# Issuing the attention matmuls one base chunk earlier in TensorE's slot, with VectorE's mask and low part ahead of the additions

## The chip, the cores and the metric

The kernel runs on one core of one Trainium2 chip. The metric is the device time of one execution in microseconds (us). Times are compared between kernels that run on the same chip, in rounds; the profile is that of one execution.

## The reference, cut to what matters

The input `x` has 64 samples of 64 channels and 1024 positions, in float32. One layer of attention by autocorrelation and one feed-forward layer with adapters follow each other, each added to its input:

```python
def attn(a):                                   # a: (64, 64, 1024)
    f = rfft(a); corr = irfft(f * conj(f))     # autocorrelation of each row
    weights, delay = top_k(corr, 6)            # int(log(1024)) = 6
    w = softmax(weights)
    return sum_k w[k] * roll(a, -delay[k])

a = (x @ B[id].T) @ A[id].T                    # rank 16, one adapter per sample
x = x + attn(a)
z = mix_w[id2].T @ x                           # 64 x 64 over the channels of a sample
out = z @ W_base.T + b_base + lora(z)          # lora: 8 experts of rank 16, the best 2 by a router, x 2.0
x = x + out
```

The first delay is zero, and the others come in pairs that mirror each other, so that five rolled copies of a row and the row itself are summed.

## The kernel before, in words

**Tiles and slots.** Two samples make a tile of 128 rows by 1024 columns; there are 32 tiles. Each engine has a program of its own, and in all of them the work runs in slots. In slot `s` the attention's matmuls of tile `s` run beside the feed-forward of tile `t = s - 3`; `m = s - 2` is the tile whose attention is being finished, and `last = s - 1` the one before the current tile. Tiles 0 to 2 are written out by hand as a prologue; the loop `slots(slot, FILL)` begins with slot 3. Slots 32 to 34 have no attention. `u = s % 4` is the place of the tile in a group of 8 samples; in the slots of `u` 0, 2 and 3 the adapters of the next group are prepared (transposes, folds and a spectrum), until slot 27.

**TensorE in a slot** (`slot` in `tensor`). First `project` (router and adapter columns, line 661) and `x_transposed` (eight transposes of the row, line 596). Then eight chunks `base(t, c)`, each of six matmuls 128x512 on line 522 (high and low parts), which make up most of the slot. Between chunks stand the attention's steps, in fixed order: `b_times_x` (line 606), `bx_repeated` (line 612), `spectrum` (line 619) and `adapter_out` (line 626). After chunk 5 comes `h_transposed` (line 666), after chunk 7 `experts` (line 522 again), then `mixed(m)` (line 650) and `correlation(s)` (line 522 on `c_ps`). An engine works strictly in the order of its program, so a step whose semaphore is late holds all that stands behind it.

**What each step waits for.** `b_times_x` needs both halves of the transposed row, copied out of PSUM by ScalarE (line 870). `bx_repeated` needs VectorE's `bx_masked` (line 1140). `spectrum` needs VectorE's `stack_low` (line 1040, `s_t`), which needs ScalarE's `stack_high` (line 877), which needs `bx_repeated`. `adapter_out` needs ScalarE's square of the spectrum (line 888). The same square releases `powers` on GpSimd (lines 1315 to 1323), whose result goes through ScalarE (`eo_hi`, line 909) and VectorE (`eo_low`, line 1040, `eo_lo`) into `correlation`. `experts` needs VectorE's low part of the transposed adapter rows (line 1040, `ht_lo`).

**VectorE in a slot** runs `top_delays(last)`, the first half of `router(t, 0)`, the additions `add_rolled(m, 3)` and `add_rolled(m, 4)` with `bx_masked(s)` and `stack_low(s)` between them, the second half of the router, `weights` and `add_y` of `last` (line 1091), `add_rolled(last, 0)`, `(last, 1)`, `ht_lo`, `add_rolled(last, 2)`, `eo_low`, the addition of the output (line 1206) and `mixed_low`. Each `add_rolled` (line 1099, 128x1024) adds a rolled copy that a gather has brought.

**GpSimd in a slot** issues the gathers 0 to 2 of `last` (indirect DMAs, line 1296), runs `powers(s)`, and issues the gathers 3 and 4. There are three buffers for rolled copies, so gather 1 of `last` waits for the end of `add_rolled(m, 3)`, gather 2 for that of `add_rolled(m, 4)`, gather 3 for `add_rolled(last, 0)` and gather 4 for `add_rolled(last, 1)`. In slot 3 GpSimd then adds the bias to tile 0 (line 1280).

**DMA.** The SyncE queue stores a tile once its output has been added, and behind that store it loads the next mix matrices, adapters and rows. ScalarE's queue writes `y` twice to memory (line 901), behind its copy `ht_hi` of the transposed adapter rows (line 954), which waits for `h_transposed`; the gathers read from there.

Of the kernel before, what the change touches and what calls it, by code (L numbers as in the profile page):

```python
# [140 lines left out]
def tiles(nc, v):  # L141
# [6 lines left out]
    with ExitStack() as ctx:  # L148
# [212 lines left out]
        def has(t):  # L361
            return 0 <= t < NT
# [153 lines left out]
        def _(pe):  # L516
# [20 lines left out]
            def fold_transposed(g):  # L537
                pe.wait_ge(f3, 5 * g + 5)
                transposed(x_ps, [fold3[:, j, :] for j in range(4)] +
                           [fold2[:, 2 + j // 2, (j % 2) * P:(j % 2 + 1) * P] for j in range(4)]).then_inc(ft_ps, 1)  # L540
# [58 lines left out]
            def b_times_x(s, u, i):  # L599
                if u == 0:  # L600
                    pe.wait_ge(bt_out, i + 1)
                for c in range(KC):
                    if c % 4 == 0:
                        pe.wait_ge(xt_out, 2 * s + 1 + c // 4)
                    q = c % BG
                    last = pe.matmul(bx_ps[q * TR:(q + 1) * TR, :], bt[:, c, u * TR:(u + 1) * TR], xt[:, c, :],  # L606
                                     start=c < BG, stop=c >= KC - BG)
                last.then_inc(bx_mm, 1)

            def bx_repeated(s):  # L610
                pe.wait_ge(bx_out, s + 1)
                pe.matmul(s_ps, repeat, bx, start=True, stop=True).then_inc(s_mm, 1)  # L612

            def spectrum(s, u, i):
                pe.wait_ge(adapter_in[u % 2], adapter_loads(u, i))
                pe.wait_ge(s_lo, s + 1)
                pe.wait_ge(xt_out, 2 * s + 2)
                for c in range(KC):
                    last = pe.matmul(t_ps[:, c * P:(c + 1) * P], adapter[u % 2][:, L + c * P:L + (c + 1) * P],  # L619
                                     s_t[:, :], start=True, stop=True)  # L620
                last.then_inc(spec_mm, 1)
# [85 lines left out]
            def slot(s, u, i):  # L707
                t, m, g = s - LAG, s - LAG + 1, i + 1
                attn, ffn, prep = has_attn(s), has(t), has_group(g)
                if ffn:  # L710
                    project(t)
                if attn:
                    x_transposed(s, 0)
                    x_transposed(s, 1)
                for c in range(KC):
                    if ffn:
                        base(t, c)
                    if c == 0 and u == 2 and prep:
                        if ffn:
                            pe.wait_ge(x2_l, 2 * t + 2)  # L720
                        fold_transposed(g)
                    if c == 1 and attn:
                        b_times_x(s, u, i)
                    if c == 2 and attn:
                        bx_repeated(s)
                    if c == 2 and u == 0 and prep:
                        if ffn:
                            pe.wait_ge(x2_l, 2 * t + 2)
                        a_transposed(g)
                    if c == 3 and attn:  # L730
                        spectrum(s, u, i)
                    if c == 3 and u == 2 and prep:
                        a_spectrum(g, False)
                    if c == 4 and attn:
                        adapter_out(s, u)
                    if c == 4 and u == 2 and prep:
                        a_spectrum(g, True)
                    if c == 4 and u == 3 and prep:
                        b_transposed(g)
                    if c == 5 and ffn:  # L740
                        h_transposed(t)
                if ffn:
                    experts(t)
                if has(m):
                    if prep and u == 0:
                        pe.wait_ge(at_out, 2 * g + 2)
                    if prep and u == 2:
                        pe.wait_ge(g_h, 2 * g + 2)
                        pe.wait_ge(g_lo_sp, g + 1)
                    if prep and u == 3:  # L750
                        pe.wait_ge(bt_out, g + 1)
                    mixed(m)
                if attn:
                    correlation(s)
# [283 lines left out]
        def _(dve):  # L1038
# [63 lines left out]
            def router(t, half):  # L1102

                n = [RS * t + 4 * half]

                def step(ins, wait=True):
                    ins.then_inc(r_step, 1)
                    n[0] = n[0] + 1
                    if wait:
                        dve.wait_ge(r_step, n[0])  # L1110

                if half == 0:
                    dve.wait_ge(h_mm, t + 1)
                    if t > 0:
                        dve.wait_ge(hc_out, t)
                    step(dve.max(rval[:, :], h_ps[:, P:HW]), False)
                    dve.wait_ge(r_step, n[0])
                    step(dve.max_index(ridx[:, :], rval[:, :], h_ps[:, P:HW]), False)
                    step(dve.tensor_scalar(rneg[:, :], rval[:, 0:1], -1.0, None, ALU.mult), True)
                    step(dve.tensor_copy(ridx_f[:, :], ridx[:, 0:2]), False)  # L1120
                    return
                dve.wait_ge(rexp_out, t + 1)
                step(dve.reciprocal(rinv[:, :], rsum[:, :]))
                step(dve.tensor_scalar(rp[:, :], rex[:, :], rinv[:, :], LORA_SCALE, ALU.mult, ALU.mult))
                step(dve.tensor_scalar(comb[:, 0, :], iota8, ridx_f[:, 0:1], rp[:, 0:1], ALU.is_equal, ALU.mult),
                     False)
                step(dve.tensor_scalar(comb[:, 1, :], iota8, ridx_f[:, 1:2], rp[:, 1:2], ALU.is_equal, ALU.mult))
                step(dve.tensor_tensor(combine[:, :], comb[:, 0, :], comb[:, 1, :], ALU.add))

                dve.tensor_tensor(hc.rearrange("p (e r) -> p e r", e=E),  # L1130
                                  h_ps[:, 0:P].rearrange("p (e r) -> p e r", e=E),
                                  combine[:, :].unsqueeze(2).broadcast_to([P, E, R]), ALU.mult
                                  ).then_inc(hc_out, 1)

            def bx_masked(s):

                dve.wait_ge(bx_mm, s + 1)
                if s > 0:
                    dve.wait_ge(eo_l, s)
                dve.tensor_tensor(bx, bx_ps, mask, ALU.mult).then_inc(bx_out, 1)  # L1140

            def stack_low(s):
                dve.wait_ge(s_hi, s + 1)
                low(s_t[2 * TR:STK, :], s_ps[2 * TR:STK, :], s_t[2 * TR:STK, :]).then_inc(s_lo, 1)
# [24 lines left out]
            def slot(s, u, i):  # L1169
                t, m, last, g = s - LAG, s - LAG + 1, s - 1, i + 1  # L1170
                attn = has_attn(s)
                if has(last):
                    top_delays(last, last % 2)
                if has(t):
                    router(t, 0)
                if has(m):
                    add_rolled(m, 3)
                if attn:
                    bx_masked(s)
                if has(m):  # L1180
                    add_rolled(m, 4)
                if attn:
                    stack_low(s)
                if has(t):
                    router(t, 1)
                if has(last):
                    weights(last)
                    add_y(last)
                if has(last):
                    add_rolled(last, 0)  # L1190
                    if u == 2 and has_group(g):
                        spectrum_low(g)
                    add_rolled(last, 1)
                if has(t):
                    dve.wait_ge(ht_h, t + 1)
                    low(ht_lo[:, :], ht_ps, ht_hi[:, :]).then_inc(ht_l, 1)
                if has(last):
                    add_rolled(last, 2)
                if attn:
                    eo_low(s)  # L1200
                if has(t):
                    rows = row[t % NROW]
                    dve.wait_ge(out_mm, t + 1)
                    if t == 0:
                        dve.wait_ge(biased, 1)
                    dve.tensor_tensor(rows[:, :], o_ps[:, :], rows[:, :], ALU.add).then_inc(out_add, 1)  # L1206
                if has(m):
                    mixed_low(m)
# [165 lines left out]
```

## Time and profile before

| | |
|---|---|
| median of 3 runs | 815.74 us (814.56 to 817.09) |
| the profiled execution | 816.4 us, of which the traced span is 814.5 us |
| TensorE busy | 766.9 us, 94% of the span |
| VectorE busy | 595.7 us, 73% |
| GpSimd busy | 408.0 us, 50% |
| ScalarE busy | 364.6 us, 45% |

Busy time of TensorE is modelled: matmuls follow one another before the earlier one has ended, so a gap of one or two tenths of a microsecond can stand between two starts while the engine counts as busy. What sits in a slot is read from the starts of its groups.

### The profile page before, as it was taken

Reading aid. Unit: us, or ns where it says so; the run is one execution under the profiler, and the core shown is the slowest. Engines: PE = TensorE matmul, PEld = TensorE weight load, DVE = VectorE, ACT = ScalarE, POOL = GpSimd, SP = SyncE. Lnnn points to the kernel's source line nnn. Section 1 sums busy time; section 2 is a strip of 40 time slices with the busy share of each in tenths; the row PEclk is TensorE's granted clock in tenths of the full one; section 3 lists DMA queues with packets and bytes.
Section 4 is the critical chain, followed back from the end, with each engine's and each line's share of the span. In section 5 each row is a group of like instructions: output and inputs, shape, how many; then the busy total and the mean of one; then the engine's idle time right before and its main releaser. Section 6 shows DMA issues by size and latency. Waiting matters only on the chain.

```text
span 814.5 us, 14450 instructions
## 1 busy us (share of the span) xinstructions
PE 766.9 (94%) x4828; PEld 652.4 (80%) x4828; DVE 595.7 (73%) x1397; ACT 364.6 (45%) x655; POOL 408.0 (50%) x446
## 2 busy tenths in 40 slices
PE   1956699999999999999999999999999999999997
PEld 1745687888888888888887888888888888888886
DVE  2256787887878778887877778787878778778842
ACT  3465335444554445444553445444554444444311
POOL 0113475565567554665566554665567554444410
PEclk9876799999999999999999999999999999999999
DMA  7859677888888988888878787888977978886621
GB/s 184 249 155 276 220 249 238 254 257 240 258 250 260 259 272 244 260 249 227 284 238 275 229 284 232 267 251 227 284 248 251 263 242 273 254 246 203 204 81 52
DMA packets 65661, 193.20 MB, mean 237 GB/s; under 512 B 13548, under 2 KB 23180, under 8 KB 62612
## 3 DMA queue, kind: packets, MB, share of 16 engines
q0 software_dynamic: 23040, 83.90, 35.6%
q1 hardware_dynamic: 31988, 72.93, 30.8%
q10 hardware_dynamic: 10560, 35.47, 11.2%
q8 instruction: 38, 0.62, 0.3%
q14 instruction: 35, 0.29, 0.1%
HBM read 117.55 MB, written 50.33 MB: 206 GB/s over the span
## 4 chain that ended last, share of the span: by engine, by line
PE 74%; DVE 10%; DMA 7%; ACT 3%; issue 2%; POOL 1%; SPq 1%; ACTq 0%; DVEq 0%; POOLq 0%
PE o_ps L522 40%; PE h_ps L661 6%; PE x_ps L650 5%; PE c_ps L522 5%; DMA rolled<-y_d,off 4%; PE x_ps L547 4%; PE t_ps L596 3%; PE t_ps L619 2%; PE x_ps L529 2%; DVE row L1099 2%; PE t_ps L606 2%; DMA y_d<-y 2%; PE t_ps L626 1%; DVE row L1091 1%; DMA row<-in_L_cond_B 1%
## 5 line engine op out<-in xcount | busy, mean ns | idle before, releaser
L1296 POOL DMA_INDIRECT rolled<-y_d,off x160 | 169.5, 1060 | 251.2 <-DVE row L1099 139.4
L1099 DVE SCALAR_TENSOR_TENSOR row<-rolled,weight,row 128x1024 f32<-128x1024 f32 x160 | 216.3, 1352 | 23.8 <-DMA rolled<-y_d,off 19.5
L522 PE MATMUL o_ps<-wt_hi,x_hi 128*128 128x512 f32 x512 | 217.2, 424 | 0.9 <-ACT o_ps L915 0.6
L522 PE MATMUL o_ps<-wt_lo,x_hi 128*128 128x512 f32 x512 | 202.5, 395 | 0.0
L522 PE MATMUL o_ps<-wt_hi,x_lo 128*128 128x512 f32 x512 | 202.5, 395 | 0.0
L522 PEld LDWEIGHTS o_ps<-wt_hi,x_hi 128*128 128x128 f32 x512 | 96.5, 188 | 25.9 <-issue 5.8
L522 PEld LDWEIGHTS o_ps<-wt_hi,x_lo 128*128 128x128 f32 x512 | 96.2, 188 | 23.1
L522 PEld LDWEIGHTS o_ps<-wt_lo,x_hi 128*128 128x128 f32 x512 | 96.8, 189 | 15.7
L1315 POOL TENSOR_TENSOR eo<-turn 1x128 f32<-1x128 f32 x32 | 24.6, 769 | 109.2 <-ACT turn L888 109.1
L1319 POOL TENSOR_TENSOR turn<-turn 128x256 f32<-128x256 f32 x64 | 69.5, 1105 | 2.6
L661 PE MATMUL h_ps<-aw,turn 128*128 128x136 f32 x512 | 66.0, 283 | 0.0
L650 PEld LDWEIGHTS x_ps<-mix,row 128*128 128x128 f32 x512 | 62.0, 192 | 2.7
L661 PEld LDWEIGHTS h_ps<-aw,turn 128*128 128x128 f32 x512 | 63.3, 194 | 0.1
L650 PE MATMUL x_ps<-mix,row 128*128 128x128 f32 x512 | 62.3, 275 | 0.0
L888 ACT ACTIVATE turn<-t_ps 128x1024 f32<-128x1024 f32 x32 | 32.8, 1026 | 64.8 <-PE t_ps L619 62.9
L870 ACT ACTIVATE turn<-t_ps 128x512 f32<-128x512 f32 x64 | 34.9, 595 | 56.1 <-PE t_ps L596 56.1
L920 ACT ACTIVATE turn<-x_ps 128x512 f32<-128x512 f32 x64 | 38.5, 602 | 43.4 <-PE x_ps L650 43.3
L1040 DVE TENSOR_TENSOR eo_lo<-eo,eo_hi 128x640 fp32r<-128x640 f32 x32 | 26.3, 822 | 38.7 <-ACT eo_hi L909 38.7
L1040 DVE TENSOR_TENSOR x_lo<-x_ps,x_hi 128x512 fp32r<-128x512 f32 x64 | 43.1, 688 | 15.1 <-ACT x_hi L922 14.7
L895 ACT ACTIVATE y<-t_ps 128x1024 f32<-128x1024 f32 x32 | 33.3, 1040 | 32.4 <-PE t_ps L626 29.4
L877 ACT ACTIVATE s_t<-t_ps 96x128 fp32r<-96x128 f32 x32 | 8.8, 275 | 85.7 <-PE t_ps L612 83.7
L1206 DVE TENSOR_TENSOR row<-o_ps,row 128x1024 f32<-128x1024 f32 x32 | 39.0, 1219 | 10.8 <-PE o_ps L522 7.5
(167 smaller groups left out, 1446.1 us busy)
## 6 DMA issues: line engine op xcount, KB each, us to landing
y_d<-y ACTq DMA_DIRECT2D x64, 512.0 KB, 3.8
row<-in_x SPq DMA_DIRECT2D x32, 512.0 KB, 7.6
out<-row SPq DMA_DIRECT2D x32, 512.0 KB, 6.2
adapter<-g_hi SPq DMA_DIRECT2D x62, 256.0 KB
adapter<-g_lo SPq DMA_DIRECT2D x31, 256.0 KB
r<-in_L_cond_A SPq DMA_DIRECT2D x60, 64.0 KB, 3.9
r<-in_L_cond_B SPq DMA_DIRECT2D x56, 64.0 KB
rolled<-y_d,off POOLq DMA_INDIRECT x160, 7.2
```

The costliest lines, as they stand in the source:

```text
L522: last = pe.matmul(dst, a, b, start=start and n == 0, stop=stop and n == len(todo) - 1, skip_group_check=seeded_dst)
L650: last = pe.matmul(x_ps[:, c * P:(c + 1) * P], row[t % NROW][:, c * P:(c + 1) * P], mix[t % NMIX][:, :], start=True, stop=True)
L661: last = pe.matmul(h_ps[:, 0:HW], x2[:, c, :], aw[:, c, :], start=c == 0, stop=c == KC - 1)
L870: act.activation(xt[:, 4 * h:4 * h + 4, :].rearrange("p k c -> p (k c)"), t_ps[:, h * 512:(h + 1) * 512], ACT.Copy).then_inc(xt_out, 1)
L888: act.activation(turn[:, :], t_ps[:, :], ACT.Square).then_inc(sq_out, 1)
L895: act.activation(y[:, :], t_ps[:, :], ACT.Copy).then_inc(y_out, 1)
L920: act.activation(x2[:, 4 * h:4 * h + 4, :].rearrange("p k r -> p (k r)"), x_ps[:, h * 512:(h + 1) * 512], ACT.Copy).then_inc(x2_f, 1)
L1040: return dve.tensor_tensor(dst, src, hi.bitcast(F32), ALU.subtract)
L1099: dve.scalar_tensor_tensor(rows[:, :], from_buffer[:, :], weight[:, n:n + 1], rows[:, :], ALU.mult, ALU.add).then_inc(sum_step, 1)
L1206: dve.tensor_tensor(rows[:, :], o_ps[:, :], rows[:, :], ALU.add).then_inc(out_add, 1)
L1296: pool.indirect_dma_start(out=rolled[at % RB][:, :], out_offset=None, in_=y2_d[u], in_offset=bass.IndirectOffsetOnAxis(ap=off[s % 2][:, n: ...
L1319: step(pool.tensor_tensor(pw[a], pw[a], sq[:, a, 1, :, :].rearrange("p h r -> p (h r)"), ALU.add), a == 1)
```

## The change

On TensorE each of the four attention steps stands one base chunk earlier: `b_times_x` behind chunk 0, `bx_repeated` behind chunk 1, `spectrum` behind chunk 2, `adapter_out` behind chunk 3. The transposes `a_transposed` of the slots with `u = 0` go from behind chunk 2 to behind chunk 3, ahead of `adapter_out`. On VectorE `bx_masked` goes ahead of `add_rolled(m, 3)`, and `stack_low` ahead of `add_rolled(m, 4)`. Only the loop's slots change; the prologue stays.

```diff
                         fold_transposed(g)
+                    if c == 0 and attn:
+                        b_times_x(s, u, i)
                     if c == 1 and attn:
-                        b_times_x(s, u, i)
+                        bx_repeated(s)
                     if c == 2 and attn:
-                        bx_repeated(s)
-                    if c == 2 and u == 0 and prep:
+                        spectrum(s, u, i)
+                    if c == 3 and u == 0 and prep:
                         if ffn:
                             pe.wait_ge(x2_l, 2 * t + 2)
                         a_transposed(g)
-                    if c == 3 and attn:
-                        spectrum(s, u, i)
                     if c == 3 and u == 2 and prep:
                         a_spectrum(g, False)
-                    if c == 4 and attn:
+                    if c == 3 and attn:
                         adapter_out(s, u)
...
                     router(t, 0)
+                if attn:
+                    bx_masked(s)
                 if has(m):
                     add_rolled(m, 3)
                 if attn:
-                    bx_masked(s)
+                    stack_low(s)
                 if has(m):
                     add_rolled(m, 4)
-                if attn:
-                    stack_low(s)
                 if has(t):
                     router(t, 1)
```

## Rows read from the trace of the kernel before

**Rows 1.** The page: busy time by engine, and the chain's shares by engine.
```profile
PE 766.9 (94%) x4828; PEld 652.4 (80%) x4828; DVE 595.7 (73%) x1397; ACT 364.6 (45%) x655; POOL 408.0 (50%) x446
...
PE 74%; DVE 10%; DMA 7%; ACT 3%; issue 2%; POOL 1%; SPq 1%; ACTq 0%; DVEq 0%; POOLq 0%
```

**Rows 2.** Waits of the whole span: waiter, releaser: us in total, times, longest.
```profile
PEld o_ps L522 <- DVE ht_lo L1040: 4.4, 5, 1.6
...
PEld t_ps L612 <- DVE eo L1140: 2.6, 3, 1.0
...
PE o_ps L522 <- DVE ht_lo L1040: 2.1, 4, 1.2
```

**Rows 3.** TensorE in slot 13: timeline (start, us, line, tiles), last the chain's chunk.
```profile
336.70 0.64 PE L606 MATMUL t_ps<-turn,bt 128*32 128x128 f32 x16
...
338.78 0.38 PE L612 MATMUL t_ps<-eo,const 128*96 128x128 f32 x2
...
340.41 1.01 PE L619 MATMUL t_ps<-s_t,adapter 96*128 96x128 f32 x8
...
339.16 1.41 PE o_ps L522 x6
```

**Rows 4.** TensorE's timeline around the correlation in slots 5, 11 and 31.
```profile
166.22 1.95 PE L650 MATMUL x_ps<-mix,row 128*128 128x128 f32 x16
168.13 0.36 PE L522 MATMUL c_ps<-back_hi,eo_hi 128*128 128x256 f32 x1
...
305.17 1.95 PE L650 MATMUL x_ps<-mix,row 128*128 128x128 f32 x16
306.87 0.36 PE L522 MATMUL c_ps<-back_hi,eo_hi 128*128 128x256 f32 x1
...
757.33 1.95 PE L650 MATMUL x_ps<-mix,row 128*128 128x128 f32 x16
759.24 0.36 PE L522 MATMUL c_ps<-back_hi,eo_hi 128*128 128x256 f32 x1
```

**Rows 5.** ScalarE's timeline in slot 13.
```profile
333.55 1.09 ACT L870 ACTIVATE turn<-t_ps 128x512 f32<-128x512 f32 x2 [2.18 <-PE t_ps L596]
...
339.20 0.27 ACT L877 ACTIVATE s_t<-t_ps 96x128 fp32r<-96x128 f32 x1 [3.10 <-PE t_ps L612]
```

**Rows 6.** VectorE's timeline in slot 13.
```profile
335.79 1.28 DVE L1099 SCALAR_TENSOR_TENSOR row<-rolled,weight,row 128x1024 f32<-128x1024 f32 x1
337.41 0.29 DVE L1140 TENSOR_TENSOR eo<-t_ps,const 128x128 f32<-128x128 f32 x1 [0.34 <-PE t_ps L606]
337.62 1.28 DVE L1099 SCALAR_TENSOR_TENSOR row<-rolled,weight,row 128x1024 f32<-128x1024 f32 x1
339.50 0.29 DVE L1040 TENSOR_TENSOR s_t<-t_ps,s_t 32x128 fp32r<-32x128 f32 x1 [0.61 <-ACT s_t L877]
...
349.81 0.82 DVE L1040 TENSOR_TENSOR eo_lo<-eo,eo_hi 128x640 fp32r<-128x640 f32 x1 [2.10 <-ACT eo_hi L909]
```

**Rows 7.** GpSimd: first of `powers` in slot 13; line 1323's ns min/median/max.
```profile
342.56 0.71 POOL L1315 TENSOR_TENSOR eo<-turn 1x128 f32<-1x128 f32 x1 [2.45 <-ACT turn L888]
...
L1323 POOL TENSOR_TENSOR eo<-turn x32: 722/737/1722, 40.3 to 756.7; 128x256 f32<-128x256 f32 x32
```

**Rows 8.** Two stretches of slot 13: engines' busy us, granted clock, DMA share, GB/s.
```profile
331.06:344.50 13.44, 13.44 (x90) 11.21 (x89) 11.67 (x37) 4.52 (x10) 6.26 (x9) 1.00 0.96 298
...
348.50:350.00 1.50, 1.50 (x14) 1.41 (x12) 0.19 (x1) 0.76 (x2) 1.35 (x2) 1.00 0.00 0
```

**Rows 9.** Slot 17: the second addition on VectorE, the first expert matmul on TensorE.
```profile
438.48 1.30 DVE L1099 SCALAR_TENSOR_TENSOR row<-rolled,weight,row 128x1024 f32<-128x1024 f32 x1 [2.91 <-DMA rolled<-y_d,off]
...
440.03 0.51 PE L522 MATMUL o_ps<-bs_hi,ht_hi 128*128 128x512 f32 x1 [1.19 <-DVE ht_lo L1040]
```

**Rows 10.** Slots 3 and 4: the output's addition on VectorE, the repetition on TensorE.
```profile
124.86 1.23 DVE L1206 TENSOR_TENSOR row<-o_ps,row 128x1024 f32<-128x1024 f32 x1 [3.34 <-POOL row L1280]
...
133.08 0.46 PE L612 MATMUL t_ps<-eo,const 128*96 128x128 f32 x2 [0.57 <-DVE eo L1140]
```

## The prediction

> **What bounds the kernel now.** I read the page first. TensorE is busy for 94% of the span, and it holds 74% of the chain that ended last, VectorE 10% and DMA 7% [rows 1]. Most of the span is therefore TensorE's own issue, which the change leaves as it is: the same matmuls, in another order. What can be won in the loop is TensorE's waits alone, so I read those next, and then the starts of its groups, because gaps below some 0.3 us don't show as idle there.
>
> Three kinds of gap stand in the loop's part of the trace.
>
> (a) Ahead of the correlation. In slot 11 its first matmul starts 1.70 us behind the first of the mix before it (306.87 less 305.17); in slots 5 and 31 it is 1.91 us [rows 4]. Ten slots show such a surplus of 0.2 to 0.35 us over 1.70; worked out from the starts, they make 2.5 us. The reader sees why on VectorE: it sat idle for 2.10 us until ScalarE's `eo_hi`, so that `eo_lo` ended only at 350.63 [rows 6].
>
> (b) Ahead of the experts, behind VectorE's `ht_lo`: five waits. TensorE sat idle for 2.1 us ahead of four of them and its weight loads for 4.4 us ahead of all five [rows 2]; by the starts the loss is 3.1 us. The largest, 1.4 us, is in slot 17, where the second rolled addition stood 2.91 us waiting for its gather and held `ht_lo` behind it [rows 9].
>
> (c) Slot 4, the second of the loop: 0.6 us ahead of chunk 0 and 0.7 us ahead of `bx_repeated`. VectorE is late there, since the output's addition in slot 3 waited 3.34 us for GpSimd's bias [rows 10]. Of (b), 0.8 us is in this slot too.
>
> That is (2.5 + 3.1 + 1.3) = 6.9 us in all. The prologue's waits aren't touched.
>
> **The change, part by part.** Times are those of slot 13, a slot without preparation.
>
> *`b_times_x` one chunk up.* A chunk of six matmuls takes 1.41 us in the chain, so one chunk up it starts at 336.70 - 1.41 = 335.29 [rows 3]. ScalarE's two copies of the row end at 334.64 [rows 5]: 0.6 us in hand. Cost nothing; the cover is chunk 0 alone, and a copy late by more than 0.6 us would be paid one for one.
>
> *The mask.* `b_times_x` ends at 335.29 + 0.64 = 335.93. VectorE comes free of the router at 335.79, where the addition starts today [rows 6]; the mask goes first, at about 336.00 (0.07 us behind, as today), and ends at 336.29. `bx_repeated` is due at 338.78 - 1.41 = 337.37 [rows 3]: 1.1 us in hand. Without the new order on VectorE the addition's 1.28 us would stand in between, and some 0.3 us would be lost in each slot; the two halves of the edit belong together.
>
> *`add_rolled(m, 3)` and the low part.* The addition now runs at about 336.20 to 337.48, 0.4 us later than before. ScalarE's stack follows `bx_repeated` by 0.42 us, and it idled 3.10 us for it [rows 5], so it is free at 337.37: 337.79 to 338.06. VectorE, free since 337.48, takes the low part at 338.09 to 338.38. `spectrum` is due at 340.41 - 1.41 = 339.00: 0.6 us in hand, as now. `add_rolled(m, 4)` starts at 338.30 in place of 337.62, 0.7 us later. All that VectorE has behind it moves 0.3 us earlier, as the idle 0.34 and 0.61 us shrink [rows 6].
>
> *Square, adapter.* The distance from `spectrum` to `adapter_out` stays one chunk, so the square stays covered. With `u = 0` the moved `a_transposed` lies in that distance in place of ahead of `spectrum`; there the square comes some 2.2 us earlier (its eight transposes take 0.8), not 1.41. Its copies on ScalarE then stand ahead of the copy of `y`, which still ends earlier than now.
>
> *What `y` gains: nothing.* Its two stores stand behind `ht_hi`, which waits for `h_transposed` behind chunk 5, and that stays. The same holds for gather 0, which hangs on the correlation's top delays.
>
> *`powers`.* GpSimd idled 2.45 us for the square [rows 7]; 1.41 earlier leaves 1.04 us, more than the 0.7 by which gather 2 ends later. So `powers` starts 1.41 us earlier. Its five operations then lie beside other instructions of VectorE. Line 1323 now has VectorE idle beside it: 0.737 us in the median, 1.722 at most [rows 7]; moved up, it meets the last addition. I bound the end's gain by 1.41 us (nothing is longer) and 0.4 us (line 1323 takes 1.72 in place of 0.74), and take 1.0 us. The Trainium skill has a rule that speaks against the change here: by SBUF — State Buffer, section on the two sides, GpSimd and a VectorE operation with two operands in SBUF take one pair of ports in turn, the second blocked until the first has ended. The rows fit it in their two levels; by it I would give the lower gain, 0.4 us, and the sum would be 0.3 us less.
>
> *What the earlier end is worth.* `eo_lo` must come 0.2 to 0.35 us earlier to empty (a), and gets 0.4 at least: 2.4 of 2.5 us come back. Gathers 3 and 4 and the output's addition, and behind it the store and the loads of the SyncE queue, all start about 1 us earlier. That matters for (b): from its start to 344.50 slot 13 has the DMA engines at 0.96 of their time, and from 348.50 to 350.00 at 0.00 [rows 8]. The burst is one block, and what starts it earlier ends it earlier. Against that stands that gathers 1 and 2 are issued 0.4 and 0.7 us later. They lie in the burst's tail, so I let the tail come 0.6 us earlier for gather 1 (1.0 less 0.4). Slot 17 gets 0.8 of its 1.4 us, the two waits of 0.3 us near it go, slot 32 gets 0.2 of 0.3: 1.7 us of the 2.3 outside slot 4.
>
> *Slot 4.* GpSimd's bias stands behind `powers` and two gathers, so it comes 0.5 to 1.4 us earlier, and so does VectorE. But `bx_repeated` is wanted 1.41 us earlier, against 1.28 won by the order. Bounds: 0.1 to 2.0 of the 2.1 us; I take 1.0.
>
> Sum: 2.4 + 1.7 + 1.0 = 5.1, less 0.6 for new small waits (0.02 us in each of 29 slots, my estimate for covers of 0.6 us) = 4.5 us. The profiled execution, 816.4 us, would be 811.9. It lies 0.7 above the median of the runs, 815.74, so for the median 811.2 us.
>
> **The rivals.**
>
> *A: the additions eat the gain.* GpSimd and VectorE then run one after the other for the whole of `powers`, its end stays where it is, and neither the correlation nor the DMA gains; the 0.3 us that VectorE saves goes into waits on GpSimd. For it: line 1323's 1.722 us [rows 7]. Against it: nothing but one operation of five had VectorE idle beside it before, so most of this price is paid today. Slot 4 alone gains, 0.5 to 1.5 us: 814.2 to 815.2 us. By the rule above (SBUF — State Buffer) this is the outcome where each operation is blocked by a whole addition; the trace shows that for some of them.
>
> *B: slower, by the gathers.* Gathers 1 and 2 lose their place in the burst: issued later, they fall behind the adapters and rows that now come earlier. In the slots without preparation the second addition can start some 1.2 us later than in slot 13 before the experts wait; from there each microsecond is lost. Were its data 1.5 us later, the three slots that wait already would lose 1.5 each, three near the edge about 1.0 each, and four others 0.3 each: 4.5 + 3.0 + 1.2 = 8.7, less 2.4 for (a): 6.3 us slower, 822.0. For it: slot 17's 2.91 us [rows 9] and the 0.96 [rows 8]. Against it: loads are issued earlier by more than the gathers are later.
>
> *C: nothing happens.* Each of (a) to (c) is replaced by another wait of like size, for instance at `b_times_x` or at the mask (three waits of 2.6 us in all today [rows 2]): 815.7 us, give or take 1.
>
> **How the numbers follow.** About 0.3% of this kernel, 2.4 us, is what a measurement can tell from no change. My forecast (a gain of 2.5 to 7) gets 0.64. A gets 0.14 and C 0.09, nearly all of it within 0.3%. B gets 0.13, nearly all of it slower. So faster 0.64, same 0.23, slower 0.13. All the 6.9 us would give 808.8; the forecast's own range is 809.0 to 813.3. The range for 8 in 10 takes in A and C: 809.0 to 816.4.
>
> **What would show it.** Right: correlation 1.70 us behind the mix in nearly all slots; VectorE's idle time ahead of `eo_lo` down from 2.1 us; the square about 1.4 us earlier in a slot, the end of `powers` about 1.0. The prediction is wrong if `bx_repeated`, `b_times_x` or `spectrum` show waits in most slots, if line 1323's median goes above 1.5 us and `eo_lo` ends no earlier, or if the additions wait longer for their gathers.

## The result and the profile after

The changed kernel takes 813.25 us in the median of 11 runs (809.36 to 816.02) against 816.77 us for the kernel before in the same rounds: a ratio of 0.9947, with a 95% interval of 0.9924 to 0.9970. In a second set of rounds, on another occasion, it was 0.9940 (0.9920 to 0.9960). That is 3.5 to 6 us by the medians. The forecast, 811.9 us for an execution of 816.4, is a ratio of 0.9945, so its sign and size are confirmed; the way that it went was in part another, and that the sum came out is in part luck. The forecast median, 811.2 us, lies 2 us below the measured one, and half of that is the kernel before, which takes 1.0 us more in these rounds than in the three runs that the forecast started from.

The page of the changed kernel: busy time by engine, and the chain by engine, against [rows 1].

```profile
PE 767.7 (95%) x4828; PEld 655.3 (81%) x4828; DVE 614.1 (76%) x1397; ACT 367.6 (45%) x655; POOL 433.4 (53%) x446
...
PE 82%; DVE 6%; DMA 5%; ACT 2%; issue 2%; SPq 1%; POOL 1%; ACTq 0%; POOLq 0%; DVEq 0%
```

TensorE does the same work and holds 82% of the chain in place of 74%: the chain leaves it less often. VectorE and GpSimd have the same instructions as before and are busy for 18 and 25 us more. On GpSimd line 1319 takes 27.7 us more and line 1323 11.8, while line 1315 takes 10.3 less. For line 1323 and for VectorE's `eo_lo` the experiments show that the two engines hold each other; for the rest this is only the reading that fits.

The profiled span is 811.9 us, 2.6 less than before. Read from the first `project` of slot 3 to the end, it is 709.8 us in place of 714.0: the loop won 4.1 us, while the unchanged prologue took 1.5 us more in this execution (slot 3 began at 102.05, before at 100.56; in the thirteen profiles of this study it began anywhere from 98.7 to 102.1). So the account is made over the loop.

TensorE's timeline in slot 13, which begins at 331.29 where it began at 331.06 before; the rows answer to [rows 3, 4].

```profile
335.50 0.64 PE L606 MATMUL t_ps<-turn,bt 128*32 128x128 f32 x16
...
337.58 0.38 PE L612 MATMUL t_ps<-eo,const 128*96 128x128 f32 x2
...
339.20 1.01 PE L619 MATMUL t_ps<-s_t,adapter 96*128 96x128 f32 x8
...
349.06 1.95 PE L650 MATMUL x_ps<-mix,row 128*128 128x128 f32 x16
350.76 0.36 PE L522 MATMUL c_ps<-back_hi,eo_hi 128*128 128x256 f32 x1
```

Against the slot's start each step stands 1.4 us earlier, none of the three waits, and the correlation follows the mix by 1.70 us. All ten surpluses of (a) are gone.

VectorE and GpSimd in the same slot, in that order; last the durations of GpSimd's line 1323 (ns, least, median, most). They answer to [rows 6, 7].

```profile
336.21 0.29 DVE L1140 TENSOR_TENSOR eo<-t_ps,const 128x128 f32<-128x128 f32 x1
336.42 1.28 DVE L1099 SCALAR_TENSOR_TENSOR row<-rolled,weight,row 128x1024 f32<-128x1024 f32 x1
338.30 0.29 DVE L1040 TENSOR_TENSOR s_t<-t_ps,s_t 32x128 fp32r<-32x128 f32 x1 [0.60 <-ACT s_t L877]
338.62 1.29 DVE L1099 SCALAR_TENSOR_TENSOR row<-rolled,weight,row 128x1024 f32<-128x1024 f32 x1
...
346.63 1.56 DVE L1099 SCALAR_TENSOR_TENSOR row<-rolled,weight,row 128x1024 f32<-128x1024 f32 x1
349.59 0.82 DVE L1040 TENSOR_TENSOR eo_lo<-eo,eo_hi 128x640 fp32r<-128x640 f32 x1 [1.40 <-ACT eo_hi L909]
```

```profile
341.35 0.45 POOL L1315 TENSOR_TENSOR eo<-turn 1x128 f32<-1x128 f32 x1 [0.22 <-ACT turn L888]
...
347.07 1.72 POOL L1323 TENSOR_TENSOR eo<-turn 128x256 f32<-128x256 f32 x1
...
L1323 POOL TENSOR_TENSOR eo<-turn x32: 721/1716/1725, 41.9 to 752.9; 128x256 f32<-128x256 f32 x32
```

`powers` begins 1.44 us earlier in the slot (341.35 - 331.29 = 10.06 in place of 11.50), but `eo_lo` only 0.45 us earlier (18.30 in place of 18.75). Up to the start of line 1323 the lead is kept (15.78 us of the slot in place of 17.20). Line 1323 itself now takes 1.72 us in the median where it took 0.74: it starts at 347.07, while the last addition runs (346.63 to 348.19), and ends 0.6 us after that.

The waits of the whole span behind `ht_lo` and behind the gathers (waiter, releaser: us in total, times, longest), against [rows 2].

```profile
DVE row L1099 <- DMA rolled<-y_d,off: 9.2, 11, 2.3
...
PEld o_ps L522 <- DVE ht_lo L1040: 1.4, 3, 0.6
...
PE o_ps L522 <- DVE ht_lo L1040: 0.2, 1, 0.2
```

By the starts, the loss of (b) is 0.6 us in place of 3.1. The wait of slot 17 [rows 9] is gone.

Something new stands in slots 10 and 22. Slot 10: the correlation on TensorE, then VectorE's `eo_lo`, then GpSimd's gather 4 and its low part `a_low` of the next group's adapters (line 1274).

```profile
282.76 1.95 PE L650 MATMUL x_ps<-mix,row 128*128 128x128 f32 x16
285.36 0.36 PE L522 MATMUL c_ps<-back_hi,eo_hi 128*128 128x256 f32 x1 [0.65 <-DVE eo_lo L1040]
```

```profile
282.23 2.98 DVE L1040 TENSOR_TENSOR eo_lo<-eo,eo_hi 128x640 fp32r<-128x640 f32 x1
...
280.98 0.94 POOL L1296 DMA_INDIRECT rolled<-y_d,off  x1 [2.51 <-DVE row L1099]
281.93 2.60 POOL L1274 TENSOR_TENSOR g_lo<-r,g_hi 128x1024 fp32r<-128x1024 f32 x1
```

`eo_lo` takes 2.98 us in place of 0.82, the correlation starts 2.60 us behind the mix, and 0.9 us are lost; slot 22 loses 1.0 in the same way.

Slot 4 still waits, TensorE's `bx_repeated` there and, before it, VectorE's addition of the output in slot 3, against [rows 10].

```profile
132.50 0.46 PE L612 MATMUL t_ps<-eo,const 128*96 128x128 f32 x2 [0.72 <-DVE eo L1140]
...
125.46 1.22 DVE L1206 TENSOR_TENSOR row<-o_ps,row 128x1024 f32<-128x1024 f32 x1 [3.87 <-POOL row L1280]
```

So the 6.9 us of waits that stood in the loop are 3.5 us now: 0.6 behind `ht_lo`, 0.9 at `bx_repeated` of slot 4, 0.1 ahead of its chunk 0, and 1.9 new ones behind `eo_lo`. That is 3.4 of the 4.1 us; most of the rest is slot 3, which lasted 23.1 us in place of 23.5. This last part isn't the change's doing: TensorE's granted clock stood at 0.50 (1.2 GHz) until 103.42 us in the trace before and until 104.10 in this one, that is for the first 2.9 and 2.05 us of slot 3, and at that level the matmuls of `project` start 0.23 us apart in place of 0.12.

### The profile page after: what moved, and what is told of

It reads as the page before. It is cut to its first block, busy times and chain, and to the rows that moved or that the text cites. A ratio compares the mean times of both kernels' runs of the same rounds, so it can differ in the third digit from the quotient of the medians.

```text
span 811.9 us, 14450 instructions
## 1 busy us (share of the span) xinstructions
PE 767.7 (95%) x4828; PEld 655.3 (81%) x4828; DVE 614.1 (76%) x1397; ACT 367.6 (45%) x655; POOL 433.4 (53%) x446
## 4 chain that ended last, share of the span: by engine, by line
PE 82%; DVE 6%; DMA 5%; ACT 2%; issue 2%; SPq 1%; POOL 1%; ACTq 0%; POOLq 0%; DVEq 0%
PE o_ps L522 45%; PE h_ps L661 7%; PE x_ps L650 6%; PE c_ps L522 5%; DMA rolled<-y_d,off 4%; PE t_ps L596 3%; PE t_ps L619 3%; PE x_ps L547 3%; PE x_ps L529 2%; PE t_ps L606 2%; PE t_ps L626 2%; DVE row L1099 2%; PE t_ps L522 1%; DVE eo_lo L1040 1%; PE t_ps L612 1%
## 5 line engine op out<-in xcount | busy, mean ns | idle before, releaser
L1296 POOL DMA_INDIRECT rolled<-y_d,off x160 | 166.1, 1038 | 288.4 <-DVE row L1099 163.2
L1099 DVE SCALAR_TENSOR_TENSOR row<-rolled,weight,row 128x1024 f32<-128x1024 f32 x160 | 224.9, 1405 | 15.4 <-DMA rolled<-y_d,off 9.2
L522 PEld LDWEIGHTS o_ps<-wt_hi,x_lo 128*128 128x128 f32 x512 | 96.2, 188 | 23.1
L1319 POOL TENSOR_TENSOR turn<-turn 128x256 f32<-128x256 f32 x64 | 97.2, 1538 | 2.6
L1040 DVE TENSOR_TENSOR eo_lo<-eo,eo_hi 128x640 fp32r<-128x640 f32 x32 | 30.6, 957 | 28.1 <-ACT eo_hi L909 28.1
L522 PE MATMUL c_ps<-back_hi,eo_hi 128*128 128x256 f32 x128 | 40.2, 314 | 5.8 <-DVE eo_lo L1040 5.8
L1323 POOL TENSOR_TENSOR eo<-turn 128x256 f32<-128x256 f32 x32 | 45.1, 1410 | 0.0
```

Source lines behind the costliest of these rows:

```text
L522: last = pe.matmul(dst, a, b, start=start and n == 0, stop=stop and n == len(todo) - 1, skip_group_check=seeded_dst)
L1040: return dve.tensor_tensor(dst, src, hi.bitcast(F32), ALU.subtract)
L1099: dve.scalar_tensor_tensor(rows[:, :], from_buffer[:, :], weight[:, n:n + 1], rows[:, :], ALU.mult, ALU.add).then_inc(sum_step, 1)
L1296: pool.indirect_dma_start(out=rolled[at % RB][:, :], out_offset=None, in_=y2_d[u], in_offset=bass.IndirectOffsetOnAxis(ap=off[s % 2][:, n: ...
L1319: step(pool.tensor_tensor(pw[a], pw[a], sq[:, a, 1, :, :].rearrange("p h r -> p (h r)"), ALU.add), a == 1)
L1323: step(pool.tensor_tensor(eo[:, 2:4, :], both[:, :, 0:P], both[:, :, P:2 * P], ALU.subtract), False)
```

## The experiments

All kernels were timed in rounds against the kernel before, in three sets: the rows down to e4 (the kernel before took 816.77 us), e5 to e8 (816.83) and the last three (816.97). Across sets, compare ratios and not medians. Since the prologue scatters by 3 us, the last two columns read the profile: slots 3 and 4 together, and from the start of slot 5 to that of slot 31, in us. They stand for one execution each. The granted clock at the start of slot 3 alone moves the first of them by up to 1.5 us (0.50 for the slot's first 2.9 us in the kernel before, 1.00 from its start in e1 and e8), and kernels with the same order on TensorE and VectorE from slot 5 on differ by 1.3 us in the second (e1 and e7 against e10).

| kernel | median us | ratio, 95% interval | slots 3, 4 | slots 5 to 30 |
|---|---|---|---|---|
| before | 816.77 | | 47.9 | 591.1 |
| the change | 813.25 | 0.9947 (0.9924 to 0.9970) | 46.8 | 588.3 |
| e1: TensorE's order alone | 814.38 | 0.9971 (0.9949 to 0.9994) | 48.4 | 587.1 |
| e2: VectorE's order alone | 826.58 | 1.0138 (1.0113 to 1.0162) | 48.6 | 600.9 |
| e3: half of TensorE's order | 814.57 | 0.9974 (0.9954 to 0.9994) | 47.7 | 589.4 |
| e4: `a_low` behind `eo_low` | 810.60 | 0.9933 (0.9908 to 0.9959) | 46.7 | 587.8 |
| e5: bias first | 813.83 | 0.9955 (0.9928 to 0.9981) | 47.7 | 587.9 |
| e6: third addition behind `eo_low` | 815.59 | 0.9983 (0.9964 to 1.0003) | 46.2 | 591.9 |
| e7: VectorE's order in two slots | 812.76 | 0.9946 (0.9927 to 0.9965) | 47.7 | 587.1 |
| e8: e4 and e5 | 812.34 | 0.9947 (0.9920 to 0.9974) | 49.3 | 587.9 |
| e9: e4, tile 0's bias from ScalarE | 809.27 | 0.9906 (0.9882 to 0.9930) | 45.6 | 587.2 |
| e10: e9, VectorE's order in two slots | 809.50 | 0.9913 (0.9890 to 0.9936) | 45.6 | 588.4 |
| the change again | 811.00 | 0.9940 (0.9920 to 0.9960) | 46.9 | 588.1 |

**Each half alone.** The first kernel has TensorE's new order with VectorE's old one, the second the reverse.

```diff
 e1_pe_alone, against the change: VectorE
-                if attn:
-                    bx_masked(s)
                 if has(m):
                     add_rolled(m, 3)
                 if attn:
+                    bx_masked(s)
+                if has(m):
+                    add_rolled(m, 4)
+                if attn:
                     stack_low(s)
-                if has(m):
-                    add_rolled(m, 4)
```

> TensorE's four steps one chunk up, VectorE's order as before the change. Theory: the mask then stands behind the 1.28 us addition, ends at about 6.28 us of a slot where bx_repeated is due at 6.29, and TensorE waits 0.1 to 0.2 us there in the some 21 slots without folds: 2 to 4 us of the 4 are given back, ratio to the kernel before 0.998 to 1.000. Rival (VectorE's order is worth nothing, the gain is all TensorE's order): as the full change, 0.995, no waits ahead of bx_repeated.

> VectorE's new order, TensorE as before the change. Theory: the mask waits 1.6 us for b_times_x with both additions behind it, they and gathers 1 and 2 come some 2 us later, and the experts wait for the low part behind the second addition in the ten slots of 21.4 us: slower by 3 to 12 us, ratio 1.004 to 1.015. Rival (the additions have room): 1.000, with VectorE's idle time only moved.

In e1 the theory's waits are there in two slots alone. VectorE and TensorE of e1 in slot 13, then `bx_repeated` of slots 3 and 4.

```profile
335.07 1.29 DVE L1099 SCALAR_TENSOR_TENSOR row<-rolled,weight,row 128x1024 f32<-128x1024 f32 x1
336.28 0.28 DVE L1140 TENSOR_TENSOR eo<-t_ps,const 128x128 f32<-128x128 f32 x1
```

```profile
336.66 0.42 PE L612 MATMUL t_ps<-eo,const 128*96 128x128 f32 x2
...
108.58 0.46 PE L612 MATMUL t_ps<-eo,const 128*96 128x128 f32 x2 [1.95 <-DVE eo L1140]
132.64 0.46 PE L612 MATMUL t_ps<-eo,const 128*96 128x128 f32 x2 [1.67 <-DVE eo L1140]
```

In slot 13 the mask begins 1.21 us behind the addition (its recorded 1.29 us overlap the next start) and ends at 336.56, 0.1 us ahead of `bx_repeated`, which stands where it does in the full change. From slot 5 on e1's slots are 0 to 0.07 us longer, and its first addition of `last` comes 1 us earlier. Over slots 5 to 30 it is 1.2 us quicker than the change, whose two long `eo_lo` it doesn't have, and 0.7 us quicker than e4 below, which hasn't them either but loses 0.6 us ahead of the experts in each of two slots; e10 and e9 differ by 1.2 us the other way, so nothing is shown there. In slots 3 and 4, where VectorE comes late from the prologue, e1 loses 3.9 us at `bx_repeated` by the starts, against 0.9 in the change. Part of that is TensorE coming there earlier, since `project` of slot 3 ran at full clock and was 1.1 us shorter; the two slots together took 1.6 us more. So in the profiles VectorE's order pays in two slots of 29. The times alone don't tell e1 from the change: the intervals of the ratios overlap.

e2 came out as the theory had it: the mask waited for `b_times_x` (its waits grew to 51.5 us in 31 slots), the weight loads of the experts waited 10.9 us behind `ht_lo`, and the correlation lost some 9 us. With TensorE's order unchanged the additions have no room to stand behind the mask.

**Half of TensorE's order.** `spectrum` and `adapter_out` stay where they were.

```diff
 e3_half_up, against the kernel before: TensorE (VectorE as in the change)
+                    if c == 0 and attn:
+                        b_times_x(s, u, i)
                     if c == 1 and attn:
-                        b_times_x(s, u, i)
-                    if c == 2 and attn:
                         bx_repeated(s)
```

> b_times_x and bx_repeated one chunk up and VectorE's new order, but spectrum and adapter_out where they were. Theory (the gain hangs on the square and what follows it being earlier): powers starts as before, eo_low ends as before, the correlation again starts 1.9 us behind the mix in the slots of 21.4 us, and the waits on gathers come back: ratio 0.998 to 1.001. Rival (the gain is VectorE's 0.3 us and the mask out of the additions' way): 0.995, correlation 1.70 us behind the mix.

The result lies between the two. With the square as late as before, `eo_lo` still began some 0.2 us earlier (18.52 us into slot 13 in place of 18.75), and that emptied most of (a): the correlation's surpluses fell from 2.5 us in ten slots to 0.7 in two. But the waits behind the gathers stayed. e3's waits, as above:

```profile
DVE row L1099 <- DMA rolled<-y_d,off: 26.2, 25, 2.8
...
PEld o_ps L522 <- DVE ht_lo L1040: 4.2, 7, 1.3
```

With gathers 1 and 2 later and nothing earlier that feeds them, VectorE waits 26.2 us for them, more than the 19.5 of before. By the starts, TensorE's loss of (b) is 2.3 us in e3, where it was 3.1 before and 0.6, 1.7, 1.5 and 1.4 in four kernels with the full order (the change, e4, e5, the change again). So the earlier square seems to take off a part of (b) that the half order leaves, but these profiles differ among themselves by 1.1 us, and neither its size nor the burst's share in it is shown. VectorE's waits are no measure of it: in e1 and e7 they come to 19.8 and 24.9 us, and TensorE loses 0.3. Most of (a) needed only the 0.2 us that e3 has without the earlier square.

**Who holds `eo_lo`.**

```diff
 e4_low_behind, against the change: GpSimd
                 if u == 2 and has_group(g):
+                    pool.wait_ge(eo_l, s + 1)
                     a_low(g)
```

> The full change, and GpSimd's a_low in the slots with u = 2 waits until eo_low of the slot has ended. Theory (eo_low of 2.98 us in slots 10 and 22 was blocked by a_low on GpSimd, which had started 0.3 us ahead of it): no eo_low above 1.3 us, no correlation over 1.8 us behind the mix, 0 to 2 us faster than the full change, by how many slots that falls on: ratio 0.992 to 0.995. Rival (something else, a late gather, lengthens it): an eo_low of over 2 us stays in some slots.

`eo_lo`'s durations (ns, least, median, most) in the change and in e4:

```profile
L1040 DVE TENSOR_TENSOR eo_lo<-eo,eo_hi x32: 810/825/2990, 48.7 to 755.5; 128x640 fp32r<-128x640 f32 x32
```

```profile
L1040 DVE TENSOR_TENSOR eo_lo<-eo,eo_hi x32: 809/825/827, 46.6 to 753.1; 128x640 fp32r<-128x640 f32 x32
```

No long `eo_lo` and no late correlation are left. The change's second profile had one such slot (2.985 us at most), and e5's, without this wait, had none; so one profile without them wouldn't settle it, and e6 below does. In time e4 (0.9933) isn't clear of the change (0.9947). In slot 10 the chain is: the third addition began 0.1 us late (0.3 in slot 22, where the trace names gather 2 as what it waited for); GpSimd's gather 4 then stood ahead of that addition and took 0.94 us, in place of 1.94 in the slots with `u = 2` in which it begins behind it; and so `a_low` began 0.3 us ahead of `eo_lo`.

**The third addition behind `eo_low`.** This asks directly whether line 1323 waits for that addition.

```diff
 e6_add_behind, against the change: VectorE
-                if has(last):
-                    add_rolled(last, 2)
                 if attn:
                     eo_low(s)
+                if has(last):
+                    add_rolled(last, 2)
```

> The full change, with VectorE's third rolled addition moved behind eo_low. Theory (GpSimd's line 1323 takes 1.7 us because it has to wait for that addition, as in turns): its median falls from 1.716 back to about 0.74 us and eo_low begins about 1 us earlier in a slot, at some 17.3 in place of 18.3 us; the output's addition comes 0 to 0.5 us later, as the moved addition lies ahead of it; time within 1 us of the full change, ratio 0.993 to 0.996. Rival (line 1323 is long for another reason): 1.7 us stays, eo_low stays at 18.3.

e6: line 1323's durations, `eo_lo` of a usual slot, and `eo_lo` of slot 10 with GpSimd's `a_low`.

```profile
L1323 POOL TENSOR_TENSOR eo<-turn x32: 718/732/1722, 38.7 to 753.1; 128x256 f32<-128x256 f32 x32
...
346.41 0.83 DVE L1040 TENSOR_TENSOR eo_lo<-eo,eo_hi 128x640 fp32r<-128x640 f32 x1 [1.90 <-ACT eo_hi L909]
...
278.85 3.58 DVE L1040 TENSOR_TENSOR eo_lo<-eo,eo_hi 128x640 fp32r<-128x640 f32 x1 [0.51 <-ACT eo_hi L909]
...
279.35 2.38 POOL L1274 TENSOR_TENSOR g_lo<-r,g_hi 128x1024 fp32r<-128x1024 f32 x1
```

Line 1323 is back at 0.73 us and `eo_lo` begins at 17.33 us of the slot in place of 18.30, as forecast. The time is not (0.9983, where 0.993 to 0.996 was expected): in all six slots with `u = 2` from slot 6 to slot 26 `eo_lo`, with nothing ahead of it now, meets `a_low` and takes over 3.3 us, and the correlation behind it loses 0.7 us in each. In slot 10 `eo_lo` is recorded from 278.85 on, 0.5 us ahead of `a_low`, and still ends 0.7 us behind it. So the hold was shown twice, once in each direction.

**Slot 4.** Two kernels move tile 0's bias to the head of GpSimd's slot 3: e5 alone, e8 together with e4's wait. e7 is e8 with VectorE's new order kept in slots 3 and 4 and the old one after.

```diff
 e5_bias_first, against the change: GpSimd
+                if t == 0:
+                    bias_added(0)
                 if has(last):
                     gather(last, (u - 1) % U, range(3))
...
-                if t == 0:
-                    bias_added(0)
```

> The full change, and GpSimd adds tile 0's bias at the head of slot 3 instead of at its end. Theory (the waits of slot 4 come from the output's addition in slot 3, which waited 3.87 us for that bias): that wait goes, bx_repeated of slot 4 waits under 0.2 us in place of 0.9, slot 4 lasts under 22.8 us in place of 23.65; about 1 us of the whole, ratio to the kernel before 0.992 to 0.995. Rival (VectorE is late in slot 4 from the prologue's work anyway): slot 4 stays at 23.4 us or more.

> The full change with both edits on GpSimd: a_low behind eo_low and the bias of tile 0 first. Theory: both gains add up, no eo_low above 1.3 us and slot 4 under 22.8 us: 1 to 3 us faster than the full change, ratio 0.990 to 0.994. Rival (the gains are within the noise of the gathers): as the full change, 0.995.

> TensorE's new order, VectorE's new order only in slots 3 and 4 and its old one from slot 5 on, GpSimd's bias first and a_low behind eo_low. Theory (VectorE's new order is worth something only in the two slots in which VectorE comes late; from slot 5 on the old one costs under 0.1 us a slot and starts the later additions 1 us earlier): no wait of over 0.3 us at bx_repeated, 1 to 2 us faster than the full change, ratio 0.990 to 0.994. Rival (the new order matters in all slots): waits of 0.2 us or more at bx_repeated from slot 5 on, ratio 0.995 or more.

Slot 4 came down to 22.1 us in all three, as the theory had it. But slot 3 rose to 25.6 us (27.2 in e8), the two together took longer than in the change, and all three ratios came out above the range expected. e5's VectorE and GpSimd in slot 3:

```profile
101.31 4.13 DVE L1062 TENSOR_SCALAR in_even<-idx 128x3 f32<-128x3 uint32 x1
...
100.70 2.38 POOL L1274 TENSOR_TENSOR g_lo<-r,g_hi 128x1024 fp32r<-128x1024 f32 x1
103.02 2.39 POOL L1280 TENSOR_TENSOR row<-row,bias 128x1024 f32<-128x1024 f32 x1
```

An operation on 128x3 numbers that takes 0.17 us elsewhere stood for 4.13 us, from its start at 101.31 until 105.44, when both of GpSimd's operations had ended. In the change, where `a_low` runs there without the bias behind it (104.00 to 106.38), the same operation stood for 1.81 us, from 104.61 to 106.42. `bx_repeated` of slot 3 then waited 2.06 us in e5. The wait had been moved by one slot. In e8 it came 3.5 us late by the starts, TensorE having run at full clock from the slot's start, and behind that wait the granted clock stood at 0.50 from 110.06 to 113.48; that is the rest of e8's 27.2 us. e7 lost its gain here: from slot 5 on it took 587.1 us, as e1 did.

**The bias without GpSimd.** ScalarE puts every other tile's bias into PSUM ahead of chunk 0; here it does so for tile 0 too, in the 5 us in which it idled at the prologue's end. e4's wait is in.

```diff
 e9_seed_all, against e4
-                if c == 0 and t > 0:
-                    pe.wait_ge(seeded, t)
+                if c == 0:
+                    pe.wait_ge(seeded, t + 1)
...
-                act.wait_ge(out_add, t)
+                if t > 0:
+                    act.wait_ge(out_add, t)
...
             mixed_out(0)
+            act.wait_ge(bias_in, 16)
+            act.wait_ge(w_l, 16)
+            bias_seeded(0)
             slots(slot, FILL)
...
-                    if t == 0:
-                        dve.wait_ge(biased, 1)
...
-                if t == 0:
-                    bias_added(0)
```

The first chunk's first matmul also no longer starts the accumulation of tile 0 anew.

> The full change, a_low behind eo_low, and tile 0's bias put into PSUM by ScalarE ahead of the loop, as every other tile's is, so that GpSimd adds none. Theory (slot 4 waits for the output's addition behind GpSimd's bias; the bias moved to the head of slot 3 failed only because it kept VectorE from its operands there for some 2 us more): no wait of over 0.3 us at bx_repeated in slot 3 or slot 4, slots 3 and 4 together under 45.6 us where the full change has 46.8; ratio to the kernel before 0.990 to 0.994. Rival (VectorE comes late into slot 4 in any case): bx_repeated of slot 4 still waits 0.7 us or more.

> As e9_seed_all, with VectorE's old order from slot 5 on. Theory (from slot 5 on the old order costs under 0.1 us a slot at bx_repeated and takes as much off the waits behind the gathers): within 1 us of e9_seed_all, ratio 0.989 to 0.994, the loop from slot 5 to slot 31 at 587 us. Rival (the new order pays everywhere): 2 us slower than e9_seed_all.

> The full change once more, beside the two others on one chip. All theories: 0.994 to 0.996; slot 4 at 23.6 us, bx_repeated of slot 4 waits 0.9 us; by the account that GpSimd's a_low takes VectorE's turn by chance, between none and four slots with eo_low of over 2 us.

e9's output addition of slot 3 on VectorE, and `bx_repeated` of slots 3 and 4 on TensorE.

```profile
119.69 1.23 DVE L1208 TENSOR_TENSOR row<-o_ps,row 128x1024 f32<-128x1024 f32 x1 [0.43 <-PE o_ps L522]
```

```profile
107.11 0.38 PE L612 MATMUL t_ps<-eo,const 128*96 128x128 f32 x2
...
129.24 0.38 PE L612 MATMUL t_ps<-eo,const 128*96 128x128 f32 x2
```

Neither waits, slots 3 and 4 take 45.6 us together, and the kernel is at 0.9906 (0.9882 to 0.9930), 809.27 us, where the change took 811.00 in the same rounds. That difference includes e4's wait, and the intervals of the two ratios overlap. e10, which has VectorE's new order in slots 3 and 4 too, is within the noise of e9; its slots 5 to 30 took 588.4 us where 587 was expected. So from slot 5 on VectorE's order makes no difference that was measured.

## Why the forecast came out as it did

*What could be won* was read rightly: waits of TensorE of a few tenths, visible only from the starts, in the three places (a) to (c). One of the ten surpluses of (a) is larger than was said, 0.42 us in slot 29. After the change 3.4 us of the 6.9 are gone.

*TensorE's four steps up, at no cost.* Right: 0.6, 1.1 and 0.6 us in hand were read from the rows, and none of the three waits in a slot from 5 on.

*The halves belong together.* Wrong as put: "without the new order on VectorE ... some 0.3 us would be lost in each slot". e1's slots from slot 5 on are 0 to 0.07 us longer. The mask begins 1.21 us behind the addition, whose recorded 1.28 us overlap the next start, and it ends 0.1 us ahead of `bx_repeated` where the prediction had it 0.3 us late. The order matters where VectorE is late, in slots 3 and 4.

*VectorE's later work moves 0.3 us earlier.* Wrong: its first addition of `last` began at 11.97 us of slot 13, before at 12.00. The idle time ahead of the low part stayed at 0.6 us, and what was saved ahead of the mask went into a scaling of the weights that took 0.43 us in place of 0.23.

*`powers` ends 1.0 us earlier.* Mis-sized: 0.45 us by `eo_lo`'s start, close to the lower bound of 0.4, which was worked out from line 1323 at 1.72 us. The term taken, 1.0, lay between the bounds, and line 1323 did take 1.72 us in the median, and 0.73 again in e6 with the addition out of its way. So one half of a sign of being wrong came (line 1323 above 1.5 us), and the other did not (`eo_lo` did end earlier). The Trainium skill's page SBUF — State Buffer, in its section on the two sides, says that a GpSimd operation that reads SBUF and a VectorE operation with two operands in SBUF take a shared pair of ports in turn, the second blocked until the first has ended. On line 1323 this trace agrees (1.72 us beside the addition, 0.73 in e6 without it). e6 differs from it in one point: `eo_lo`, recorded 0.5 us ahead of `a_low`, ended behind it.

*(a) comes back, 2.4 us.* The ten surpluses all went, but two new ones of 1.9 us together took most of that back (0.9 us in the second profile). This is the step that the forecast didn't have: `a_low` ahead of `eo_lo`. The prediction priced such a hold for `powers` and didn't look for it at the other pairs of operations that the change brings together.

*(b), 1.7 us outside slot 4.* In the profiled execution 2.0 us came back (0.3 in slot 32 stays), but 1.4 in the second profile of the change and 0.8 in e4 and e5, against one profile of the kernel before. That it hangs on the earlier square is likely from e3, and its size is open. The way was not as put: GpSimd's gathers 3 and 4 stand behind `powers`, and gather 3 was issued 0.44 us earlier in slot 13, not 1.0. The DMA engines' share up to 344.50 is much as it was (0.93 where it was 0.96), the stretch of the slot that had them at 0.00 [rows 8] has them at 0.00 still, and only the microsecond behind it is fuller (0.60 where it was 0.31).

```profile
331.29:344.50 13.21, 13.21 (x89) 11.06 (x88) 11.76 (x36) 4.81 (x10) 6.40 (x9) 1.00 0.93 280
...
348.73:350.23 1.50, 1.50 (x14) 1.41 (x13) 0.64 (x1) 0.82 (x2) 1.04 (x3) 1.00 0.00 0
350.23:351.23 1.00, 1.00 (x11) 1.00 (x11) 1.00 (x2) 1.00 (x3) 1.00 (x1) 1.00 0.60 102
```

*Slot 4, 1.0 us.* 0.8 us, with `bx_repeated` still waiting, as the bounds had it. e9 shows the cause: with the bias off GpSimd the wait is gone.

*New small waits, 0.6 us.* There were none of the kind meant; the 1.9 us behind `eo_lo` stand in their place. The account of the profile is so 0.6 for (a), 2.0 for (b) and 0.8 for slot 4, 3.4 us in place of 4.5. That it is this near is luck in part: (a) brought a quarter of what was put down for it, nothing was lost to small waits, and (b) was at its best in this execution.

Of the rivals, B did not come: the waits on gathers fell from 19.5 to 9.2 us (13.5 in the second profile). A is in part what happened on GpSimd, whose lead of 1.44 us shrank to 0.45, without its consequence, because (a) needed only 0.2 to 0.4 us. C came for (a) alone, in the long `eo_lo`, and its time, 815.7 us, did not.

## What to carry to other kernels

Where one engine is busy for 94% of the span, read its loss from the starts of its groups, slot by slot, and treat the first slots behind a prologue as a case of their own: here, in the profiles, they held what one half of the change was worth. A step moved earlier on one engine changes which instructions of two others run side by side; for VectorE and GpSimd list each new pair, since the second of a pair can stand for the whole length of the first. A wait can be moved by moving its cause (e5) or taken out by giving the cause to an engine that idles there (e9), and only the second shortened slots 3 and 4 (45.6 us together, where e5 took 47.7 and the change 46.8).

## What the runs showed of the hardware

An operation of VectorE can be held by GpSimd for as long as GpSimd runs one operation behind the other, even if it is small and reads one operand: 4.13 us for 128x3 numbers (e5), across the boundary of two GpSimd operations of 2.38 and 2.39 us, and 1.81 us in the change, behind the first of them alone. The hold goes both ways and shows as a longer duration, not as idle time: 2.98 and 3.58 us for an `eo_lo` of 0.82, 1.72 us for a GpSimd operation of 0.73. The busy time of the two engines rose by 18 and 25 us with no work added.
